# Third score unit of each pair placed beside the next pair's first two, masks in two halves, gate column and layer norms in other places

**Trace summary.** How to read it: one execution, slowest core, us unless ns; L and a number is a source line. 1 busy time by engine, 2 the same in 40 slices (tenths; PEclk the granted TensorE clock), 3 DMA queues, 4 the chain that set the end, 5 groups by cost and what they waited for, 6 DMA issues and landing times.

```text
span 267.8 us, 6674 instructions; the slowest of 8 cores (263.9 to 267.8 us)
## 1 busy us (share of the span) xinstructions
PE 234.3 (87%) x2675; PEld 192.3 (72%) x2675; DVE 177.1 (66%) x494; ACT 142.0 (53%) x309; POOL 51.8 (19%) x114
## 2 busy tenths in 40 slices
PE   0695989979899999599999799988899989997992
PEld 0484668768588788487997577857587979896892
DVE  2785836878758667736427984799845477559754
ACT  2482885966587886348616867454455220332400
POOL 2792020140220220202201320112020203103022
PEclk9997799999999999979999997999999999997998
DMA  5994001000000000000000000000000000000011
GB/s 127 261 306 135 1 4 42 0 2 2 1 2 2 4 1 2 0 2 2 2 0 2 0 4 0 4 2 2 0 2 0 4 2 0 2 0 0 4 39 39
DMA packets 5550, 6.76 MB, mean 25 GB/s; under 512 B 1200, under 2 KB 3632, under 8 KB 5520
## 3 DMA queue, kind: packets, MB, share of 16 engines
q1 hardware_dynamic: 5168, 6.06, 7.8%
q10 hardware_dynamic: 352, 0.28, 0.6%
HBM read 5.82 MB, written 0.52 MB: 24 GB/s over the span
## 4 chain that ended last, share of the span: by engine, by line
PE 52%; DVE 28%; ACT 8%; issue 6%; POOL 4%; DMA 1%; POOLq 0%; DVEq 0%; ACTq 0%
PE ps_work L970 11%; PE ps_scores L939 11%; PE ps_work L913 5%; PE ps_work L914 4%; PE ps_work L915 4%; PE ps_scores L947 3%; DVE q_lo L1371 3%; DVE qk L1398 3%; PE ps_work L1051 3%; ACT q_hi L694 2%; ACT probs L684 2%; DVE k_lo L1378 2%; DVE ssq L1385 2%; DVE normed L1262 2%; POOL probs L612 2%
## 5 line engine op out<-in xcount | busy, mean ns | idle before, releaser
L684 ACT ACTIVATE probs<-ps_scores 128x384 f32<-128x384 f32 (+1 forms) x96 | 43.5, 528 | 39.4 <-PE ps_scores L947 39.4
L574 POOL TENSOR_SCALAR_AFFINE_SELECT probs<-probs 128x384 f32<-128x384 f32 x64 | 24.1, 411 | 139.7 <-ACT probs L684 139.7
L970 PE MATMUL ps_work<-v,probs 128*64 128x66 f32 x1280 | 41.6, 225 | 0.0
L970 PEld LDWEIGHTS ps_work<-v,probs 128*64 128x64 f32 x1280 | 39.4, 140 | 2.9 <-issue 2.7
L1385 DVE TENSOR_REDUCE ssq<-sq 128x8 f32<-128x512 f32 x32 | 21.2, 681 | 14.9 <-ACT sq L746 14.6
L939 PE MATMUL ps_scores<-q_lo,k_hi 64*128 64x256 f32 (+2 forms) x128 | 28.9, 446 | 1.5 <-DVE q_lo L1371 0.9
L913 PE MATMUL ps_work<-w_lo,xT_hi 128*128 128x512 f32 x48 | 24.1, 501 | 6.3 <-DVE q_lo L1371 2.6
L746 ACT ACTIVATE sq<-ps_work 128x512 f32<-128x512 f32 x32 | 19.4, 607 | 9.6 <-PE ps_work L915 7.5
L1371 DVE SCALAR_TENSOR_TENSOR q_lo<-ps_work,wqk,q_hi 128x512 fp32r<-128x512 f32 x16 | 12.0, 748 | 17.8 <-ACT q_hi L694 17.7
L1398 DVE TENSOR_TENSOR qk<-qk,rms 128x512 f32<-128x512 f32 x32 | 21.6, 715 | 0.4 <-DVE rms L1339 0.2
L939 PE MATMUL ps_scores<-q_hi,k_lo 64*128 64x256 f32 (+2 forms) x128 | 21.1, 323 | 0.0
(11 more groups left out here) (212 smaller groups left out, 476.5 us busy)
## 6 DMA issues: line engine op xcount, KB each, us to landing
hT<-in_gate_up_T SPq DMA_DIRECT2D x3, 256.0 KB, 6.6
dn<-in_down_T SPq DMA_DIRECT2D x1, 576.0 KB, 9.0
xin<-in_x SPq DMA_DIRECT2D x2, 256.0 KB, 3.1
hT<-in_Wk SPq DMA_DIRECT2D x2, 256.0 KB, 6.3
hT<-in_Wq SPq DMA_DIRECT2D x2, 256.0 KB, 7.9
probs<-in_WkT SPq DMA_DIRECT2D x1, 512.0 KB, 6.7
hT<-in_Wv SPq DMA_DIRECT2D x2, 256.0 KB, 7.2
wp<-in_Wproj SPq DMA_DIRECT2D x1, 512.0 KB, 8.9
```

The lines of the kernel that those rows point to most:

```text
L574: last = pool.affine_select(out=v, in_=v, compare_op=ALU.is_ge, fill=0.0, base=0, pattern=[[0, len(cols)], [1, P]], channel_multiplier=-1)
L684: act.activation(pr[2 * (m % 2) + b][:, c0:c0 + n], ps_s[(3 * m + k) % 2][b][:, skipped:skipped + n], ACT.Exp).then_inc(exp_ready, 1)
L970: last = pe.matmul(y[rows_, i * P:i * P + VW], pr[h % 4][:, at:at + P // 2], vg[g][:, j, c:c + VW], start=(j == 0), stop=(j == i))
```

**Old kernel.**

| what | value |
|---|---|
| time, median of 3 runs | 269.94 us (269.53 to 270.28) |
| profiled execution, its own time | 269.55 us |
| span of its slowest core | 267.8 us (cores 263.9 to 267.8) |
| TensorE (PE) busy | 234.3 us, 87% |
| VectorE (DVE) busy | 177.1 us, 66% |
| ScalarE (ACT) busy | 142.0 us, 53% |
| GpSimd (POOL) busy | 51.8 us, 19% |
| exponentials, 96 instructions | 528 ns mean, 39.4 us idle before them |
| masks, 64 instructions | 411 ns mean |
| chain of waits, by engine | PE 52%, DVE 28%, ACT 8%, issue 6%, POOL 4% |

**Task.**

```python
x = x + layernorm(attention(layernorm(x)))        # x: 16 batches x 512 tokens x 128
x = x + layernorm(experts(layernorm(x)))

# attention
q, k, v = (x @ Wq), (x @ Wk), (x @ Wv)            # 16 heads of 64
q, k = rmsnorm(q, q_rms_w), rmsnorm(k, k_rms_w)
gate = softplus(einsum('bthd,hd->bht', k, u_n) / sqrt(D))
bias = -dist * omega_eff * gate                   # dist = max(i - j, 0)
attn = softmax(where(causal, q @ k.T / sqrt(D) + bias, -inf))
y = (attn @ v) @ Wproj

# experts: top 4 of 16 inside the top 2 of 4 groups
h = silu(x @ gate_w.T) * (x @ up_w.T)
out = combine_weights * (h @ down_w.T) + shared(x)
```

**Modification.** The third score unit of a pair moves from behind pv to the front of the next slot, so that three units stand together ahead of pv, on TensorE and on ScalarE. The mask of a head becomes two instructions at other times: the diagonal blocks of units 0 and 1 after their exponentials, those of unit 2 in the next slot. The gate logits ("gl"), the alibi columns ("al") and the layer norm steps of VectorE take other places; the alibi rows are waited for pair by pair; and the tail is in another order.

```diff
-PROLOGUE = [("xT", 0)] + [("qk0", i) for i in range(7)] + [("gl", 0), ("qk0", 7), ("tk", 0), ...]
+PROLOGUE = [("xT", 0)] + [("qk0", i) for i in range(8)] + [("gl", 0), ("tk", 0), ...]
 FIRST_SLOTS = [
-    [("qk1", 0), ("tq", 1), ("tk", 1), ("qk1", 1), ("qk1", 2)],
+    [("tq", 1), ("tk", 1), ("qk1", 0), ("qk1", 1), ("qk1", 2)],
...
-    [("tq", 7), ("tk", 7), ("qk0", 6), ("ty", 5), ("qk0", 7), ("gl", 0), ("v0", 0)],
-    [("tq", 0), ("tk", 0), ("v0", 1), ("ty", 6), ("v0", 2), ("v0", 3), ("al", 0)],
+    [("tq", 7), ("tk", 7), ("gl", 0), ("qk0", 6), ("ty", 5), ("qk0", 7), ("v0", 0)],
+    [("tq", 0), ("tk", 0), ("v0", 1), ("ty", 6), ("al", 0), ("v0", 2), ("v0", 3)],
 SECOND_SLOTS = [
...
-    [("xnT", 0), ("tq", 4), ("tk", 4), ("route", 0), ("ty", 2), ("al", 1), ...],
+    [("tq", 4), ("tk", 4), ("xnT", 0), ("ty", 2), ("route", 0), ("al", 1), ...],
...
-LATE_TURN = 0
-EARLIER_DOWN = (3, 6)
-EARLIER_OUT = 5
+EARLY_SPLITS = 2
+LATE_TURN = 1
+EARLIER_DOWN = (5, 8)
...
+def before(t, m):
+    return (t, m - 1) if m else (t - 1, len(SLOTS[t]) - 1)
...
-        LATE_PROJ_BANKS = LATE_BANKS
+        LATE_PROJ_BANKS = [ps_s[0][0], ps_s[0][1], ps_y, ps_s[1][1]]
...
 # GpSimd
-            def mask(t, m, b):
-                pool.wait_ge(exp_ready, nth(t, 0, N_S, 6 * m + 4 + b))
-                for cols in ([COL[0], COL[1], COL[2]], [COL[3]]):
...
+            def mask(t, m, b, first, second):      # two diagonal blocks in one instruction
...
+            def mask_early(t, m):
+                for b in range(2):
+                    pool.wait_ge(exp_ready, nth(t, 0, N_S, 6 * m + 2 + b))
+                    mask(t, m, b, 0, 1)
+            def mask_late(t, m):
+                for b in range(2):
+                    pool.wait_ge(exp_ready, nth(t, 0, N_S, 6 * m + 4 + b))
+                    mask(t, m, b, 3, 2).then_inc(probs_ready, 1)
...
-                for m in range(PAIRS // 2):
-                    alibi_row_pattern(m)
+                alibi_row_pattern(0)
                 for n, (k, g) in enumerate(W_CHUNKS[FAST_CHUNKS:]):
+                    if n == EARLY_SPLITS:
+                        pool.wait_ge(q_scaled, 1)
+                        for m in range(1, PAIRS // 2):
+                            alibi_row_pattern(m)
                     split_w1(n, k, g)
...
                 for m in range(PAIRS):
+                    if (t, m) != (0, 0):
+                        mask_late(*before(t, m))
+                    mask_early(t, m)
+                    if (t, m) == (B - 1, PAIRS - 1):
+                        mask_late(t, m)
                     if m == 2 and t == 1:
                         ln_rsqrt("ln2", t, -1)
-                    mask(t, m, 0)
-                    mask(t, m, 1)
                     if m == PROJ_SLOT and t == 1:
                         ln_rsqrt("lna", t, -1)
...
 # ScalarE
-                    for k in range(3):
-                        exps(t, m, k, 0)
-                        exps(t, m, k, 1)
+                    units = [(t, m, 0), (t, m, 1)]
+                    if (t, m) != (0, 0):
+                        units.insert(0, (*before(t, m), 2))
+                    if (t, m) == (B - 1, PAIRS - 1):
+                        units.append((t, m, 2))
+                    for unit in units:
+                        exps(*unit, 0)
+                        exps(*unit, 1)
...
-                    if 0 <= i - EARLIER_OUT < NT:
-                        earlier_output(i - EARLIER_OUT)
+                for m in range(NT):                # after all silus
+                    earlier_output(m)
...
 # TensorE
-                        if (t, m) == (0, 0):
-                            pe.wait_ge(al_rows_ready, PAIRS // 2)
+                    if k == 0 and t == 0 and m < PAIRS // 2:
+                        pe.wait_ge(al_rows_ready, m + 1)
...
                 for m in range(PAIRS):
+                    if (t, m) != (0, 0):
+                        scores(*before(t, m), 2)
                     scores(t, m, 0)
                     scores(t, m, 1)
                     for kind, h in pvs(t, m):
                         piece(t, kind, h)
-                    scores(t, m, 2)
+                    if (t, m) == (B - 1, PAIRS - 1):
+                        scores(t, m, 2)
                     for kind, i in others(t, m):
                         piece(t, kind, i)
...
-                piece(1, "wbc", 6)
                 late_project(0, [LAST])
                 late_project(1, [LAST]).then_inc(late_proj, 1)
+                piece(1, "wbc", 6)
+                pe.wait_ge(wbc_used, nth(B - 1, -1, NB - 1, 4))
+                late_project(2, range(LAST + 1))
                 piece(1, "wbc", 7)
-                pe.wait_ge(wbc_used, nth(B - 1, -1, NB - 1, NB - 2))
-                for m in range(HALF, NT):
-                    last = late_project(m, range(LAST + 1))
-                last.then_inc(late_proj, 1)
+                late_project(3, range(LAST + 1)).then_inc(late_proj, 1)
...
 # VectorE
                     if (kind, i) == ("qk0", 4):
+                        gate_weights()
                         root_fixed(-1, 1, 0, 0)
                         scale_pair(-1, 1, 0, 0)
-                    if (kind, i) == ("qk0", 5):
-                        gate_weights()
...
-                    if t == 0 and m == 2:                       # slot start
-                        ln_apply("ln1", normed, rows(xin), t, 1)
...
-                    if t == 1 and m == 2:                       # after pv's normalisation
-                        ln_apply("lna", normed, rows(normed), t, -1)
-                        ...
-                        ln_statistics("ln2", rows(x1), t, -1)
...
                         if kind == "tk":
-                            if t == 0 and m == 7:
-                                alibi_columns(t, 1, 0)
...
+                            if t == 0 and m == 3:
+                                ln_apply("ln1", normed, rows(xin), t, 1)
                             if t == 1 and m == 2:
-                                ln_apply("ln2", normed, rows(x1), t, -1)
+                                ln_apply("lna", normed, rows(normed), t, -1)
+                                ...
+                                ln_statistics("ln2", rows(x1), t, -1)
...
+                    if t == 0 and m == 6:                       # slot end
+                        alibi_columns(t, 1, 0)
+                    if t == 1 and m == 2:
+                        ln_apply("ln2", normed, rows(x1), t, -1)
...
-                for i in range(3, NB - 1):
+                for i in range(3, 6):
                     piece(1, "wbc", i)
                 late_attention_stats(0)
+                piece(1, "wbc", 6)
                 late_residual(0)
+                piece(1, "wbc", 7)
                 late_attention_stats(1)
...
-                dve.wait_ge(down_ready, nth(B - 1, -1, 1, 0))
-                ln_statistics("lno", tiles(EARLIER_BANK), B - 1, -1)
                 route_compare(B, -1, chain)
...
                     late_weigh(0, i)
+                dve.wait_ge(down_ready, nth(B - 1, -1, 1, 0))
+                ln_statistics("lno", tiles(EARLIER_BANK), B - 1, -1)
```

More of the change, by code:

```diff
@@ L21 @@
 GROUPS_KEPT, EXPERTS_KEPT = 2, 4
-PROLOGUE = [("xT", 0)] + [("qk0", i) for i in range(7)] + [("gl", 0), ("qk0", 7), ("tk", 0), ("v0", 0), ("v0", 1), ("tq", 0)]
+PROLOGUE = [("xT", 0)] + [("qk0", i) for i in range(8)] + [("gl", 0), ("tk", 0), ("v0", 0), ("v0", 1), ("tq", 0)]
 PROLOGUE += [("v0", 2), ("v0", 3), ("al", 0)]
 FIRST_SLOTS = [
[1 row of a table removed]
[1 row of a table added]
     [("tq", 2), ("tk", 2), ("qk1", 3), ("ty", 0), ("qk1", 4), ("qk1", 5)],
@@ L562, in alibi_row_pattern @@
                                    ALU.mult, ALU.add).then_inc(al_rows_ready, 1)
-            def mask(t, m, b):
-                pool.wait_ge(exp_ready, nth(t, 0, N_S, 6 * m + 4 + b))
-                for cols in ([COL[0], COL[1], COL[2]], [COL[3]]):
[L568 to L576, removed]
+            def mask(t, m, b, first, second):
+                gap = COL[second] - COL[first]
+                v = pr[2 * (m % 2) + b][:, COL[first]:COL[second] + P]
+                v = bass.AP(v.tensor, v.offset, [list(v.ap[0]), [gap, 2], [1, P]])
+                return pool.affine_select(out=v, in_=v, compare_op=ALU.is_ge, fill=0.0, base=0,
+                                          pattern=[[0, 2], [1, P]], channel_multiplier=-1)
+            def mask_early(t, m):
[6 more added lines that the diff above has]
+                    mask(t, m, b, 3, 2).then_inc(probs_ready, 1)
             def split_w1(n, k, g):
@@ L1199, in tail @@
                 earlier_down(1)
+                pe.wait_ge(late_out, late_nth("lna_1"))
                 late_scores(0)
                 pe.wait_ge(late_lo, 1)
-                pe.wait_ge(late_out, late_nth("lna_1"))
                 for i in range(NB):
@@ L1637, in iteration @@
                 for m in range(PAIRS):
-                    if t == 0 and m == 2:
```

(15 more changed lines are left out.)

**After the run.** Slower: a run takes 3.9% more time than it did.

The changed kernel takes 279.85 us (median of 5 runs) against 269.53 us of the kernel before on the same chip. The ratio is 1.039, with a 95% interval of 1.035 to 1.043: about 10.5 us slower. (Two of its five runs, near 288 us, were disturbed on one die and are not in the ratio; the other three took 279.31 to 279.85 us.)

A forecast was written before the change was run, and what follows sets the result against it. The prediction took TensorE, 87% busy, to bound the slots, with gains only in its few long waits and the clock behind them. Gains of 9 us less costs of 4 and 2.5 us gave 267.5 us, between 261 and 273 us.

The forecast's parts named there:

- 9 us of gains: Across the kernel: TensorE's four long waits shortened, about 1.5 us of clock back, the tail perhaps 1 us; about 9 us.
- The two costs that it named: Late second units in eight to ten of 15 slots, 4 us; a late mask in the second batch, 2.5 us.
- The second unit waits for the exponentials: Slots' second score unit reuses banks sooner, starting about half a microsecond late in eight to ten of 15 slots: 4 us.
- pv waits for masks that stand behind a layer norm root on GpSimd: Second batch, pair 1: the late mask stands behind GpSimd's lna root, so pv starts 2 to 3 us late; 2.5 us.
- TensorE's four waits that it counted: Savings on TensorE: about 1 us of the first, nearly all the second, perhaps 1.5 us of the third, and the fourth.
- at full clock, as forecast: Behind TensorE's second wait the granted clock was 0.84 over 11.0 us; about 1.5 us would come back.
- The way to the other side: Late second unit stalls TensorE 0.7 us in all 15 slots and lowers its clock: about 275 us; chance of slower 0.36.

**Why the prediction was wrong.**

It forecast 267.5 us, 9 us of gains against 6.5 us of costs. Measured were 279.85 us, ratio 1.039 [1.035, 1.043]. Direction and size both failed. The two costs that it named are the real ones, but both were set far too low, and it put the cost of the other new places at nothing.

The main cause is the new order of the score units with the masks in two halves. Put alone on the kernel before, it makes it 12.7 us slower (ratio 1.0474 [1.0422, 1.0526]); taken out of the changed kernel, it leaves 1.6 us of the 10.5 us (1.0061 [1.0023, 1.0099]). It costs in two ways, waits of a score unit for its banks and, the larger one, waits of pv for late masks with slow pv behind them. Repairing both while keeping the third unit ahead of pv gives 1.0056 [1.0015, 1.0097].

- **The second unit waits for the exponentials.** The prediction said 4 us: half a microsecond in eight to ten slots, from exponentials that start 1.75 us into a slot and take 0.9 us. Measured: 9.8 us in ten waits, 1.0 us each. The mechanism was right, the size was not. The 1.75 us came from one slot of the second batch. In slots 5 to 7 of the first batch ScalarE also splits expert weights, the exponentials start 2.3 us or more into the slot, and the waits are 1.1 to 1.6 us. In slot 3 of the second batch it is 1.9 us: the roots of the key norms on ScalarE stood in front of the exponentials, waiting for sums that VectorE made only after its layer norm block. That block was moved there by another part of the change; with the order alone this wait is 0.2 us and the sum of all 7.4 us. In the old order the reuse of the banks had the 2.5 us of pv in front of it.
- **pv waits for masks that stand behind a layer norm root on GpSimd.** The prediction saw this for the norm of the attention output in the second batch, 2 to 3 us late, and priced it at 2.5 us in all. It missed the same for the first layer norm of the next batch, in the first batch's slots, and the clock. Measured: two waits of 2.3 us. On the slowest core three pv then took 4.0, 4.2 and 4.2 us in place of 2.5, at a granted clock of about 0.6 over them; two stood right behind these waits, the third behind the 1.9 us wait for exponentials. Putting the two roots behind the late masks took 6.1 us off the changed kernel (ratio 1.0162 [1.0107, 1.0217]) and made the two slots 7.7 us shorter together (medians of the 8 cores): this is the larger of the two costs. The Trainium skill, in "PSUM — Partial Sum Buffer" under "Engine vs sequencer instructions", calls the queues of ScalarE, VectorE and GpSimd strict FIFO. This case agrees: late masks whose exponentials had ended more than 2 us before ran only when the root had ended (152.40 us after 152.43 us, to the precision of GpSimd's records).
- **The gains of 9 us.** This is the other step that failed: removed waits were added up, and what the same work costs in its new place was left out. TensorE's four waits that it counted (3.0, 2.8, 2.6 and 1.5 us) are indeed gone or cut to 0.7 us in the changed kernel. But with the order of the units put back, the other new places alone were worth -1.6 us, and under the new order about +2 us (281.75 against 279.85 us, 1.0474 against 1.039). With the order put back the slot lengths show both sides (medians of the 8 cores, against the kernel before). Five slots are 0.3 to 1.6 us shorter, and so are the prologue (1.2 us) and the tail (0.6 us), 6.3 us together. Three slots are 8.2 us longer: slot 3 of the second batch by 5.1 us, ahead of which VectorE's layer norm block now stands, and slots 3 and 4 of the first batch by 2.0 and 1.2 us; the first layer norm of the next batch now stands in the former. In the slot of the second batch a pv waited 1.7 us for masks behind a root and TensorE 1.8 us for VectorE's y_pair, and in slot 3 of the first 1.9 us for v in place of 0.8; behind them the granted clock fell on all 8 cores in the second batch and on 7 in the first.
- **Single waits moved on.** In the prologue of the changed kernel the 3.0 us before the gate logits became 3.2 us before the alibi transpose and 1.6 us before the q transposes, though the prologue as a whole is shorter (24.1 to 22.3 us from the first matmul to the first score unit, medians of the 8 cores). The alibi columns did save 2.8 us, and the slot behind them ran in 9.37 us in place of 11.01 us at full clock, as forecast, but the slot that lost the wait kept its 12.7 us: 1.6 of them are a new wait for exponentials and 0.8 a new wait for v.
- **The way to the other side** that the prediction named came closest: a late second unit in all slots with the clock, about 275 us. It had fewer slots than 15, but longer waits, and twice the masks.

One finding bears on how such costs are judged. With the third unit moved ahead of the last piece of its slot and the roots left, the 9.8 us of waits vanished and the time did not change (ratio 1.0394 [1.0341, 1.0447]); with the roots moved too, the same edit was worth the step from 1.0162 to 1.0056, about 2.8 us. The other way round, moving the roots was worth 6.1 us by itself and 9.1 us beside that edit (1.0394 to 1.0056). The two costs overlap: a wait for an event that does not come earlier takes up part of what was saved ahead of it, and the totals of the waits view (9.8 + 4.6 us) do not add up to what each repair gives. The overlap is not the whole of it, as the edit also made slots 3 and 5 of the second batch 3.7 us longer.

Not settled: what in the moved blocks costs the 8.2 us of the three slots, the waits themselves or the lower clock behind them. The parts of the change other than the order were not tried one by one, and the slots give only where the time was lost.

**What to carry to other kernels.**

Before moving a consumer's input closer to its use, ask what was running in its shadow: here pv covered the exponentials and the reuse of their banks, and no work was saved by giving that up. When an instruction on an in-order engine is split or delayed, list what already stands in the queue between the old and the new place; a small job that waits for another engine becomes a wait of whoever needs the delayed one. And price a removed wait at what the next wait leaves of it, not at its own length: repair all waits of one chain together before judging one. Compare slot lengths over all cores as well as waits: they show what a move costs elsewhere.

**What the runs showed of the hardware.**

Holes of about 2 us on TensorE often cost more than themselves, and not always. In the changed kernel 16 pv (two on each of the 8 cores) stand right behind a 2.3 us wait for masks: 11 took 3.9 to 4.7 us in place of 2.55, 5 took 2.55. On the slowest core the granted clock over such a pv was about 0.6. Behind the 1.9 us wait for exponentials pv took 4.1 to 4.2 us on all 8 cores; with the two roots moved, the same wait was followed by 3.5 us on four cores and by 2.55 us on the other four. Waits of 1.1 to 1.6 us in slots 5 to 7 of the first batch were followed by pv at 2.55 us on every core. The length of a hole alone did not tell whether the clock fell.

In the prologue VectorE's small casts and additions for the alibi columns ran far slower beside GpSimd. In the kernel before, GpSimd was idle then (its last instruction had ended at 21.7 us), and a pair of them took a third of a microsecond:

```profile
30.63 0.33 DVE L1447 CAST alibi_tok<-w_gate 128x32 bf16<-128x32 f32 x2
30.99 0.35 DVE L1450 TENSOR_TENSOR alibi_rest<-w_gate,alibi_tok 128x32 f32<-128x32 f32 x2
31.38 0.33 DVE L1453 CAST alibi_tok<-alibi_rest 128x32 bf16<-128x32 f32 x2
```

After the change they meet alibi rows and weight splits on GpSimd, which the change had moved there, and a pair takes 0.8 to 1.4 us, as the timelines of the two engines show:

```profile
26.28 0.82 DVE L1471 CAST alibi_tok<-w_gate 128x32 bf16<-128x32 f32 x2
27.14 1.25 DVE L1474 TENSOR_TENSOR alibi_rest<-w_gate,alibi_tok 128x32 f32<-128x32 f32 x2
28.42 1.42 DVE L1477 CAST alibi_tok<-alibi_rest 128x32 bf16<-128x32 f32 x2
```

```profile
25.43 2.33 POOL L566 TENSOR_SCALAR alibi_queries<-th,consts 128x512 bf16<-128x512 f32 x3 [8.53 <-DVE qk L1422]
27.71 0.60 POOL L593 CAST w_hi<-hT 128x512 fp32r<-128x512 f32 x1
28.40 1.26 POOL L595 TENSOR_TENSOR w_lo<-hT,w_hi 128x512 fp32r<-128x512 f32 x1
```

The kernel with the order undone shows the same (0.82, 1.24 and 1.42 us). The same lines of the changed kernel, run again for other heads of the second batch just after GpSimd's masks had ended (167.97 us), take the old time:

```profile
168.04 0.33 DVE L1471 CAST alibi_tok<-w_gate 128x32 bf16<-128x32 f32 x2
168.40 0.35 DVE L1474 TENSOR_TENSOR alibi_rest<-w_gate,alibi_tok 128x32 f32<-128x32 f32 x2
168.79 0.33 DVE L1477 CAST alibi_tok<-alibi_rest 128x32 bf16<-128x32 f32 x2
```

It fits what the Trainium skill says in "SBUF — State Buffer", "SBUF: two separate sides": VectorE and GpSimd share a pair of ports, and a GpSimd operation, or a VectorE operation that works in a two-port mode or has two inputs in SBUF while GpSimd reads there, holds it for the whole instruction. Here the durations and the coincidence in time are shown, and the lock itself is not, nor whether these casts use both ports; no run took GpSimd's work away from there. The 3.2 us that TensorE waits for the alibi transpose are in large part these: from the second factor of the gate to the end of the last small operation it is 2.0 us before (30.18 to 32.20) and 5.1 us after (25.46 to 30.60).
